# Four value pieces per group instead of six, and later loads, in an attention and mixture-of-experts kernel

## The edit

The product of probabilities and values has one piece for each key tile, from the diagonal to the last query (512, 384, 256 and 128 columns), instead of six pieces of 256, 256, 192, 192, 256 and 128. The first piece keeps its slot, the next one comes two slots after it, the others one by one. In the last group, after slot 95, one piece stands in the first slot instead of two. The first expert weights are loaded at slot 6 alone; the second weights move from slot 6 to slot 44, and the token rows of the two batches from slot 6 to slots 18 and 36. The steps that split the weights move by four slots, and the two sums of token rows and output bias from slots 30 and 45 to 35 and 56.

```diff
-VALUE_PIECES = ((0, 0, 2 * P), (0, 2 * P, T), (1, P, 5 * P // 2), (1, 5 * P // 2, T), (2, 2 * P, T), (3, 3 * P, T))
+VALUE_PIECES = tuple((i, P * i, T) for i in range(NT))
...
     def put_values(slot, gg, pieces=range(len(VALUE_PIECES))):
         for piece in pieces:
-            put(slot + piece, "values", *divmod(gg, NG), piece)
+            put(slot + piece + (piece > 0), "values", *divmod(gg, NG), piece)
...
-    put(6, "load_w2")
     put(6, "load_w1")
+    put(18, "load_x", 0)
+    put(36, "load_x", 1)
+    put(44, "load_w2")
     for i in range(W_PIECES):
-        put(24 + 8 * i, "split_high", i)
-        put(26 + 8 * i, "split_low", i)
-    put(30, "residual_in", 0)
-    put(45, "residual_in", 1)
+        put(28 + 8 * i, "split_high", i)
+        put(30 + 8 * i, "split_low", i)
+    put(35, "residual_in", 0)
+    put(56, "residual_in", 1)
...
-    put_values(s, B * NG - 1, (0, 1))
-    for piece in range(2, len(VALUE_PIECES)):
+    put_values(s, B * NG - 1, (0,))
+    for piece in range(1, len(VALUE_PIECES)):
         put(s + 1, "values", 1, NG - 1, piece)
...
             def load_w1():
-                sp.dma_start(x_tok[:, 0], x_in[0]).then_inc(x_loaded[0], 16)
                 sp.dma_start(w1, w1_in).then_inc(w1_loaded, 16)
-                sp.dma_start(x_tok[:, 1], x_in[1]).then_inc(x_loaded[1], 16)
+
+            def load_x(b):
+                sp.dma_start(x_tok[:, b], x_in[b]).then_inc(x_loaded[b], 16)
```

More of the change, by code:

```diff
@@ L544, in _ @@
                 read_stack(n)
-            stages = {"load_w2": load_w2, "load_w1": load_w1, "write_stack": write_stack, "read_stack": read_stack,
+            stages = {"load_w2": load_w2, "load_w1": load_w1, "load_x": load_x, "write_stack": write_stack, "read_stack": read_stack,
                       "spread": spread, "store": store}
```

## The computation

```python
# x: [16, 512, 128]
q, k, v = (x @ Wq.T + bq), (x @ Wk.T + bk), (x @ Wv.T + bv)      # 16 heads of 8
scores = where(mask, -inf, einsum('bqhd,bkhd->bhqk', q, k) * scale)
out = einsum('bhqk,bkhd->bqhd', softmax(scores), v).reshape(B, T, C) @ Wo.T + bo
x = layernorm(x + out)
top2 = top_k(softmax(x @ Wg), 2)                                 # 8 experts, shares normalised
y = sum over e of share_e * (relu(x @ W1[e] + b1[e]) @ W2[e] + b2[e])    # hidden 256
x = layernorm(x + y)
```

## Baseline

| what | us |
|---|---|
| time, median of 3 runs (range) | 187.88 (185.68 to 188.68) |
| profiled execution, its own time | 187.5 |
| its span on the slowest core | 185.8 |
| spans of the eight cores | 183.1 to 185.8 |
| TensorE busy | 164.7 (89%) |
| VectorE busy | 112.3 (60%) |
| ScalarE busy | 104.3 (56%) |
| GpSimd busy | 53.9 (29%) |
| value matmuls (L770), busy | 28.0, 384 instructions |

### One profiled run, no edit

One profiled execution on the slowest core, in us unless ns is written; L12 is line 12 of the kernel. 1 busy time (PEld: TensorE's weight loads), 2 busy tenths in 40 slices (PEclk: granted clock), 3 DMA queues, 4 the chain that ended last, 5 costly groups with the idle time before them and its releaser, 6 DMA issues.

```text
span 185.8 us, 3118 instructions; the slowest of 8 cores (183.1 to 185.8 us)
## 1 busy us (share of the span) xinstructions
PE 164.7 (89%) x991; PEld 104.6 (56%) x991; DVE 112.3 (60%) x425; ACT 104.3 (56%) x203; POOL 53.9 (29%) x104
## 2 busy tenths in 40 slices
PE   6889888985898989989989889899999999999960
PEld 5687766462455465665664545665666565566520
DVE  7389788675248678676697616064644808744231
ACT  8898596461548566663653676913384546354111
POOL 7766075220626455322114423300020000200002
PEclk9999999999669999999978999999999999999998
DMA  3526847999302102000000000145200034530001
GB/s 94 155 67 169 246 108 209 257 308 251 104 0 53 37 10 75 4 0 0 0 4 0 2 0 4 58 173 153 76 0 0 0 95 134 168 119 0 0 0 56
DMA packets 8688, 14.81 MB, mean 80 GB/s; under 512 B 1680, under 2 KB 2960, under 8 KB 8416
## 3 DMA queue, kind: packets, MB, share of 16 engines
q1 hardware_dynamic: 8672, 14.61, 26.8%
HBM read 10.51 MB, written 3.70 MB: 76 GB/s over the span
## 4 chain that ended last, share of the span: by engine, by line
PE 53%; issue 15%; ACT 10%; DMA 8%; DVE 5%; SPq 5%; POOL 1%; POOLq 1%; ACTq 0%; DVEq 0%
PE ps L770 10%; PE ps L755 9%; PE ps L875 8%; PE ps L725 7%; PE ps L858 6%; DMA sbc<-w_in 6%; ACT probs L1005 3%; DMA wqk<-wqk_in 2%; SPq L491 2%; ACT q_full L995 2%; PE ps L700 2%; DVE ps L1140 1%; PE ps L737 1%; PE ps L793 1%; PE ps L739 1%
## 5 line engine op out<-in xcount | busy, mean ns | idle before, releaser
L1140 DVE CUSTOM_DVE_ANT_0 ps<-ps,neg 128x512 f32<-128x512 f32 (+3 forms) x128 | 60.3, 514 | 24.1 <-PE ps L725 23.2
L1005 ACT ACTIVATE probs<-ps 128x512 f32<-128x512 f32 (+1 forms) x96 | 47.6, 530 | 26.4 <-PE ps L755 26.3
L755 PE MATMUL ps<-q_full,k_head 128*128 128x512 f32 (+3 forms) x128 | 41.1, 370 | 6.0 <-ACT q_full L995 3.2
L603 POOL TENSOR_SCALAR_AFFINE_SELECT probs<-probs 128x128 f32<-128x128 f32 x64 | 24.6, 406 | 59.0 <-ACT probs L1005 59.0
L725 PE MATMUL ps<-k_head,q_base 128*128 128x512 f32 (+3 forms) x128 | 38.2, 343 | 1.0 <-ACT k_head L1083 1.0
L755 PEld LDWEIGHTS ps<-q_full,k_head 128*128 128x128 f32 x128 | 23.4, 194 | 23.1 <-ACT probs L1005 14.6
L1045 ACT ACTIVATE hs<-ps,packed 128x512 f32<-128x512 f32 x32 | 21.9, 689 | 24.4 <-PE ps L858 24.2
L1250 DVE TENSOR_TENSOR hs<-hs,sbc 128x512 f32<-128x512 f32 x32 | 21.3, 688 | 22.5 <-DMA sbc<-shares 12.2
L875 PE MATMUL ps<-hs,w 128*128 128x512 f32 x64 | 31.9, 595 | 0.0
L770 PE MATMUL ps<-probs,v_aug 128*32 128x256 f32 (+2 forms) x384 | 28.0, 375 | 0.7 <-POOL probs L603 0.7
L725 PEld LDWEIGHTS ps<-k_head,q_base 128*128 128x128 f32 x128 | 23.1, 200 | 2.4 <-DVE q_base L1129 1.4
(11 more groups left out here) (124 smaller groups left out, 165.9 us busy)
## 6 DMA issues: line engine op xcount, KB each, us to landing
sbc<-shares SPq DMA_DIRECT2D x16, 256.0 KB, 3.3
stacks<-y1h SPq DMA_DIRECT2D x8, 256.0 KB, 3.3
k_head<-stacks SPq DMA_DIRECT2D x24, 48.0 KB
q_base<-stacks SPq DMA_DIRECT2D x24, 48.0 KB
stacks<-y1l SPq DMA_DIRECT2D x4, 256.0 KB, 4.3
w<-w_in SPq DMA_DIRECT2D x1, 1024.0 KB, 8.7
sbc<-w_in SPq DMA_DIRECT2D x1, 1024.0 KB, 11.3
wqk<-wqk_in SPq DMA_DIRECT2D x4, 128.0 KB, 3.8
```

The lines of the kernel that those rows point to most:

```text
L603: G.affine_select(out=v, in_=v, compare_op=ALU.is_ge, fill=0.0, base=0, pattern=pattern, channel_multiplier=-1).then_inc(causal, 1)
L755: mm = nc.tensor.matmul(score_bank(n)[:, at:at + T - P * i], k_head[:, GH * g + j, P * i:P * i + P], q_full[:, (NG * b + g) % 2, P * i:T], ...
L1005: A(probs[:, gg % 2, j, at:at + width], score_bank(n)[:, 0:width], ACT.Exp).then_inc(exp_done, 1)
L1140: ins = V.tensor_tensor_reduce(scores, scores, neg[:, T - P * (i + 1):T], 1.0, MASKED, ALU.add, ALU.max, smax[:, GH * g + j, i:i + 1])
```

## Expected

TensorE was taken to set the pace in the attention stage, except where one load breaks in. 187.9 - 5.5 (load) - 2.1 (pieces) + 1 (given back) made about 181.3 us; predicted 181.0, range 178.5 to 184.0.

## Timing with the edit

New time over old: 0.9799, so faster.

| | before | after |
|---|---|---|
| time, median of 10 runs each (range) | 187.82 us (185.68 to 190.09) | 183.37 us (182.52 to 185.77) |
| ratio, 95% interval | | 0.9799 (0.9756 to 0.9843) |
| profiled execution, its own time; span of the slowest core | 187.5; 185.8 us | 183.58; 181.9 us |
| value matmuls, busy, instructions | 28.0 us, 384 | 25.0 us, 256 |
| TensorE's matmuls standing for an exponential, longest (core 6) | 2.84 us | none |

The kernel became 2.0% faster; 3.7% was forecast. Medians and ranges here are of all runs, ratios and their intervals leave out the runs in the chip's slower state, so a ratio need not be the quotient of two medians. The median lies in the range, but the ratio applied to the 187.88 us of the prediction gives 184.1 us, just above its upper end of 184.0.

A forecast was written before the change was run, and what follows sets the result against it.

The forecast's parts named there:

- 5.5 us for this: Attention stage, late load of the first expert weights: 2.8 us standing and about 2.7 us of slow clock both vanish, every core.
- the load, issued alone, lands earlier: First expert weights: landed 11 us after issue among some 2.5 MB; with 1 MB in flight, there well before slot 28.
- the fixed cost of a piece: Value pieces on the chain of waits: fixed 0.13 us each; two fewer in each of eight groups give about 2.1 us.
- the allowance of 1 us for what the pieces give back: Larger pieces crowd work into four slots; other slots lean on VectorE's row maxima, gating the next queries: 1 us lost.
- The prediction's route to a slower time: 0.99 us piece starves ScalarE and VectorE; chains grow some 0.9 us in eight groups, slow clock returns: near 190 us; 0.02.

## Review

### Why the prediction was right about the load and too high in the sum

**The main cause of the gain is that ScalarE no longer waits for the first expert weights.** Before, it stood 3.9 us at their first conversion (core 6), TensorE stood 2.84 us behind it and then took 6.69 us for work that took 4.02 us one group later, at a granted clock that averaged 0.64 from 46.5 to 51 us. Afterwards neither wait nor low clock is there. The changed loads with the old six pieces gave a ratio of 0.9815, as much as the whole change (0.9799). They took 102.0 - 97.1 = 4.9 us off the attention stage (from the first copy of queries to the last copy of values, mean of eight cores). ScalarE copies the queries of each of the eight groups once, so that the interval between two copies is the time of a group; the one interval that held the wait fell by 5.4 us, and a low clock late in the stage, on four cores instead of one, took some of it back. The prediction had 5.5 us for this: mechanism right, size near.

**Which half of the change to the loads did it is open.** The prediction said that the load, issued alone, lands earlier, and that it is asked for four slots later. Both happened. With four pieces, the loads in the old order and only the steps four slots later, the stalled interval fell from 16.4 to 11.5 us; the new order on top brought it to 10.6. The new order with the old slots was not run. Counted from the first copy of queries, ScalarE came to the first conversion after 23.0 us before the change, and the weights landed after 26.8 to 28.0 us; in the changed kernel they landed after 22.6 to 24.7 us. From these figures I estimate that the new order alone would have left ScalarE a wait of at most 1.8 us, and TensorE, which stood 1.0 us less than ScalarE before, one of at most 0.7 us. So each half alone seems to take most of the wait. The load was issued 1.3 us earlier in the stage and took 9.6 us to land instead of 11.9, means of eight cores; other copies keep the DMA engines busy all the same (0.85 of the time from 36 to 42 us, 0.94 before, core 0).

**The pieces' own saving was larger than predicted.** The prediction read the fixed cost of a piece as 0.13 us, 2.1 us for the sixteen pieces that go. The interval from the second to the third copy of queries, where neither the load nor a long hold breaks in, fell from 10.97 to 10.61 us, 0.36 us for two pieces. On the chain of waits of the changed kernel, pieces of 128 to 512 columns take 0.36, 0.57, 0.78 and 0.99 us, 0.21 us for 128 columns and a fixed 0.15 us, which makes 0.30 of that 0.36 us; the rest is not traced. With the two GpSimd steps moved that collide with them (below), four pieces are worth 97.1 - 94.4 = 2.7 us of the stage against six pieces with the same loads, and 3.0 us of the time (184.39 against 181.35).

**The step that failed is the allowance of 1 us for what the pieces give back.** It should have been 97.6 - 94.4 = 3.2 us, more than the 2.7 us that they save, and by another path than the one named, which was work crowded into four slots and row maxima that come late. VectorE negates the row maxima of each group in two tiny instructions, which TensorE needs for the next group's queries. With four pieces the second of them starts 0.11 us after a GpSimd step of 1.27 us and is held to its end: 1.20 us instead of 0.19 to 0.45, in two groups on every core. With six pieces and the same loads it starts 0.33 us ahead of that step and takes 0.40 us. TensorE stands 1.33 us at the first hold. The holds cost 1.0 us and 0.3 us in the two groups. On six of eight cores the clock falls after the first; the next group takes 13.2 to 14.6 us there and 11.6 on the two others. Moving two GpSimd steps by one and three slots, and nothing else, removed both holds on all cores and the low clock behind the first, and gave 181.35 us, ratio 0.9659. That it is near the 181.0 that was forecast is in part luck: the load brought less than its 5.5 us, the pieces more than their 2.1 us, and the forecast itself stood 0.3 us under its own sum.

The Trainium skill's page "SBUF — State Buffer", section "Who interferes with whom", says that a VectorE instruction with two SBUF inputs contends with a GpSimd instruction that reads SBUF, and that one with at most one SBUF input does not, outside VectorE's two-port modes. The trace agrees: the held instruction reads two tensors in SBUF (1.20 us), and the instruction that finds the row maxima, which reads one in PSUM and one in SBUF, takes its 0.70 us beside the same kind of GpSimd step.

**The prediction's route to a slower time, given a chance of 0.02, was closer than that.** It said that the long piece starves the other engines, that each group's chain from maxima to queries grows and that new gaps bring the low clock back. The chain did grow in two groups, and the low clock came after the first of them, but through GpSimd and not through the length of a piece; with the old loads the four pieces did end slower, by 1.1%.

Where the slow clock falls differs from core to core with the same work, and the slowest of eight cores sets the time. In the changed kernel attention took 95.1 us on the one core without a low clock in it and 98.3 us on the worst. Three of eight cores there began the stage some 1.7 us late, where one did before; this is ahead of anything that the change touches, and why is not known.

### What to carry to other kernels

When a list of one engine is shortened, look at which short instructions of the next engine now land beside long ones of a third: a shift of 0.44 us, from 0.33 us ahead of a GpSimd step to 0.11 us behind its start, turned a 0.40 us instruction that TensorE waits for into one of 1.20 us. Price a gap on TensorE with the low clock that may follow it, and look at all cores for it. And try a combined change in its parts: here the new loads gave all of the gain, and the four pieces gave 3 us only after two GpSimd steps were moved.

### What the runs showed of the hardware that was not expected

- VectorE's 128x16 instruction with two SBUF inputs took 0.19 us alone, 0.40 us begun inside a GpSimd masking step, and 1.19 to 1.22 us begun some 0.11 us after the start of a GpSimd step of 1.26 to 1.28 us on two SBUF tensors: it ended with that step, which kept its length.
- A wait of 1.33 us on all eight cores was followed by the low level of TensorE's clock (1.2 of 2.4 GHz) on six of them and not on two. TensorE was busy for 4.3 of the 6 us around it on a core where the clock fell and on one where it did not. At the low level a piece of 512 columns took 1.94 us instead of 1.06.
